# Cross-attention scores in a decoder layer: heads stacked in two halves of 64 partitions, score products in two row tiles

## The edit

The cross-attention stacks QS[1] and KS[1] become half as wide. Even heads lie in partitions 0 to 63 and odd heads in 64 to 127; within a half the blocks' rows are three partitions apart, and the last three rows of each half (61 to 63, 125 to 127) belong to the maxima. `half_scores` replaces `scores` for `c1` and `c2`: the product of an even head contracts over 61 or 64 rows of the lower half, and that of an odd head over the upper half, given by `tile_position`, alternating between the two and between two PSUM banks. The mask products stay whole, ahead of the eight. The order of heads within the projected rows changes for cross-attention (weights and biases are permuted on load; the biases are now loaded in their own order and permuted by two ScalarE copies). A stack is filled by six DMAs of half the size in place of three, and the maxima's rows by six DMAs per half pass in place of three. ScalarE's wait before it reuses a tile of parts goes by the write to DRAM, not by the stacks. The row maxima are written in a new order (L989).

```diff
--- before.py
+++ after.py
@@ -35,6 +35,8 @@
 NQ = 4
 QD = P // NQ
 HQ = H // NQ
+HALF = P // 2
+HG = H // 2
 NPV = NQ // 2
 VW = HD + 1
 NEXP = 8
@@ -64,6 +66,17 @@
 ST_STEP = ST_PAIR + 16
 ROW_STEP = 4
 ROW_AT = [0, 33, 64]
+
+
+HALF_STEP = 3
+HALF_AT = [0, 7, 14]
+KH = HALF - NSH
+
+
+def half_rows(c, g):
+
+    first = g * HALF + HALF_AT[c // 2]
+    return slice(first, first + (2 * HD - 1) * HALF_STEP + 1, HALF_STEP)
 
 
 def stack_rows(c, n):
@@ -170,8 +183,8 @@
         x2T = sb("x2T", [P, T])
         part = [sb(f"part{i}", [P, 3, T], BF16) for i in range(3)]
         rest = [sb(f"rest{i}", [P, T]) for i in range(2)]
-        QS = [sb(f"QS{i}", [KD2, HB * S], BF16) for i in range(2)]
-        KS = [sb(f"KS{i}", [KD2, HB * S], BF16) for i in range(2)]
+        QS = [sb("QS0", [KD2, HB * S], BF16), sb("QS1", [P, HB // 2 * S], BF16)]
+        KS = [sb("KS0", [KD2, HB * S], BF16), sb("KS1", [P, HB // 2 * S], BF16)]
         VA = [sb(f"VA{i}", [P, VW + NB * H * 2 * VW]) for i in range(2)]
         VA_head = [va[:, VW:VW + NB * H * 2 * VW].rearrange("p (b h d) -> p b h d", b=NB, h=H) for va in VA]
         ST = sb("ST", [P, HB // 2, ST_STEP])
@@ -202,7 +215,8 @@
         relx = OW[0:HD, 0:WPAD]
         relr = OW[0:HD, WPAD:2 * WPAD]
         relp = OW[0:HD, 2 * WPAD:2 * WPAD + 3 * WPAD // 2].bitcast(BF16).rearrange("d (p w) -> d p w", p=3)
-        brows = OW[0:NQ, 4 * WPAD:4 * WPAD + E]
+        brows = [OW[0:2, 4 * WPAD + a * E:4 * WPAD + (a + 1) * E] for a in range(2)]
+        bnat = [OW[0:2, 4 * WPAD + (2 + a) * E:4 * WPAD + (3 + a) * E] for a in range(2)]
         cmp_, cmp2 = (rest[i][:, 0:NB * NEXP * NEXP].rearrange("p (b e j) -> p b e j", e=NEXP, j=NEXP) for i in range(2))
         rank = sb("rank", [P, NB, NEXP])
 
@@ -213,6 +227,7 @@
         ld_w = [sem(f"ld_w{i}") for i in range(2)]
         ld_b = sem("ld_b")
         ld_br = sem("ld_br")
+        b_order = sem("b_order")
         ld_e = sem("ld_e")
         ld_rel = sem("ld_rel")
         ext_done = sem("ext_done")
@@ -425,6 +440,11 @@
                 rows = spread[4 * ch + SLOT[what]].rearrange("e (d h) t -> (e d) (h t)", h=H)
                 for c in range(0, NC, 2):
                     p = parts[c]
+                    if a:
+                        for g in range(2):
+                            sp.dma_start(dst[half_rows(c, g), :],
+                                         rows[p * HD:(p + 2) * HD, g * HG * T:(g + 1) * HG * T]).then_inc(stacked[what], 16)
+                        continue
                     sp.dma_start(dst[stack_rows(c, 2), :],
                                  rows[p * HD:(p + 2) * HD, :]).then_inc(stacked[what], 16)
 
@@ -432,6 +452,13 @@
 
                 sp.wait_ge(mp_step[a], 4 * (2 * ch + t) + 4)
                 for p in range(1, NSH):
+                    if a:
+                        for g in range(2):
+                            r = g * HALF + KH + p
+                            dst = QS[1][r:r + 1, t * HALF * QD:(t + 1) * HALF * QD]
+                            sp.dma_start(dst.rearrange("o (r i) -> o r i", i=QD),
+                                         MP[1][g * HALF:(g + 1) * HALF, p, t, :]).then_inc(shifted[1][t], 16)
+                        continue
                     dst = QS[a][KZ + p:KZ + p + 1, t * P * QD:(t + 1) * P * QD]
                     sp.dma_start(dst.rearrange("o (r i) -> o r i", i=QD), MP[a][:, p, t, :]).then_inc(shifted[a][t], 16)
 
@@ -563,19 +590,32 @@
                     return QS[1][0:kd, (h * NB + b) * S:(h * NB + b + 1) * S]
                 return QS[0][0:kd, h * NB * S:(h + 1) * NB * S].rearrange("k (q b) -> k q b", b=NB)[:, :, b]
 
-            def scores(s, a, kd, masked):
+            def half_scores(s, kd, masked):
+                ps, t = take_s(pe, s), s[2]
+                if masked:
+                    for g in range(2):
+                        nc.tensor.matmul(ps[:, g * BANK:(g + 1) * BANK], identb[:, :],
+                                         maskT[:, :, :].broadcast_to([P, 4, S]), start=True, stop=False,
+                                         skip_group_check=True)
+                for b in range(NB):
+                    c = (t * NB + b) * S
+                    for g in range(2):
+                        o = (g * NB + b) * S
+                        r = slice(g * HALF, g * HALF + kd)
+                        last = nc.tensor.matmul(ps[:, o:o + S], KS[1][r, c:c + S], QS[1][r, c:c + S],
+                                                start=not masked and b == 0, stop=b == NB - 1,
+                                                tile_position=(g * HALF, 0), skip_group_check=True)
+                last.then_inc(s_full, 1)
+
+            def scores(s, a, kd):
                 ps, t = take_s(pe, s), s[2]
                 for half in range(2):
-                    if masked:
-                        nc.tensor.matmul(ps[:, half * BANK:(half + 1) * BANK], identb[:, :],
-                                         maskT[:, :, :].broadcast_to([P, 4, S]), start=True, stop=False,
-                                         skip_group_check=True)
                     for j in range(NB):
                         h = 2 * t + half
                         c = (h * NB + j) * S
                         o = (half * NB + j) * S
                         last = nc.tensor.matmul(ps[:, o:o + S], KS[a][0:kd, c:c + S], queries(a, kd, h, j),
-                                                start=not masked and j == 0, stop=j == NB - 1, skip_group_check=True)
+                                                start=j == 0, stop=j == NB - 1, skip_group_check=True)
                 last.then_inc(s_full, 1)
 
             def shift_rows(s):
@@ -627,8 +667,9 @@
                     transposes(s, lambda b: xin[ch % 2][:, b, :])
                     if s == FIRST:
                         weights(0)
-                        pe.wait_ge(ld_b, 16 * 4)
-                        nc.tensor.transpose(ps_f[3][:, 0:NQ], brows, ident[0:NQ, 0:NQ]).then_inc(wt_ps, 1)
+                        pe.wait_ge(b_order, 2)
+                        nc.tensor.transpose(ps_f[3][:, 0:2], brows[0], ident[0:2, 0:2])
+                        nc.tensor.transpose(ps_f[3][:, 2:4], brows[1], ident[0:2, 0:2]).then_inc(wt_ps, 1)
                 elif what == "cT":
                     pe.wait_ge(ld_c, 16 * (ch + 1))
                     transposes(s, lambda b: cin[:, b, :])
@@ -672,7 +713,7 @@
                 elif what == "p1":
                     if t == 0:
                         pe.wait_ge(stacked["k"], 16 * NSTACK * (ch + 1))
-                    scores(s, 0, KZ, False)
+                    scores(s, 0, KZ)
                 elif what in ("m", "cm"):
                     maxima(s, int(what == "cm"))
                 elif what == "p2":
@@ -684,13 +725,13 @@
                 elif what == "c1":
                     if t == 0:
                         pe.wait_ge(c_pool, 9)
-                        pe.wait_ge(stacked["ck"], 16 * NSTACK * (ch + 1))
-                        pe.wait_ge(stacked["cq"], 16 * NSTACK * (ch + 1))
-                    scores(s, 1, KZ, True)
+                        pe.wait_ge(stacked["ck"], 16 * 2 * NSTACK * (ch + 1))
+                        pe.wait_ge(stacked["cq"], 16 * 2 * NSTACK * (ch + 1))
+                    half_scores(s, KH, True)
                 elif what == "c2":
                     if t % (NT // 2) == 0:
-                        pe.wait_ge(shifted[1][t // (NT // 2)], 16 * NSH * (ch + 1))
-                    scores(s, 1, KD2, False)
+                        pe.wait_ge(shifted[1][t // (NT // 2)], 16 * 2 * NSH * (ch + 1))
+                    half_scores(s, HALF, False)
                 elif what in ("pv", "cpv"):
                     a = int(what == "cpv")
                     pe.wait_ge(va_ready[a], ch + 1)
@@ -767,15 +808,25 @@
             for i in range(2, 4):
                 nc.scalar.dma_start(wnat[:, i, :], sw[i][0]).then_inc(ld_w[0], 16)
             for i, b in enumerate([sw[0][1], sw[1][1], cw[0][1], cw[1][1]]):
-                nc.scalar.dma_start(brows[i:i + 1, :].rearrange("o (d h) -> o d h", h=H),
-                                    b.rearrange("(o h d) -> o d h", o=1, h=H), allow_slow_non_contiguous=True).then_inc(ld_b, 16)
+                nc.scalar.dma_start(bnat[i // 2][i % 2:i % 2 + 1, :],
+                                    b.rearrange("(o e) -> o e", o=1)).then_inc(ld_b, 16)
+
+            act.wait_ge(ld_b, 16 * 4)
+            nc.scalar.copy(brows[0].rearrange("o (d h) -> o d h", h=H),
+                           bnat[0].rearrange("o (h d) -> o d h", h=H)).then_inc(b_order, 1)
+            nc.scalar.copy(brows[1].rearrange("o (d g i) -> o d g i", g=2, i=HG),
+                           bnat[1].rearrange("o (i g d) -> o d g i", g=2, i=HG)).then_inc(b_order, 1)
 
             def weights(a):
 
                 act.wait_ge(wt_ps, 5 * a + 4)
                 src = ps_s[a][:, 0:BANK].rearrange("p (w o) -> p w o", w=4)
```

(25 more changed lines are left out.)

## What the kernel has to compute

```python
def _layernorm(x, axis=-1, eps=1e-05):
    m = jnp.mean(x, axis=axis, keepdims=True)
    v = jnp.var(x, axis=axis, keepdims=True)
    return (x - m) / jnp.sqrt(v + eps)

# self-attention: x is (16, 128, 128), 16 heads of 8
attn1 = jnp.einsum('bhqd,bhkd->bhqk', q, k)
attn2 = jnp.einsum('bhqd,qkd->bhqk', q, rk2)          # rk2 = rel_k[clipped k - q]
attn = jax.nn.softmax((attn1 + attn2) / scale, axis=-1)
w1 = jnp.einsum('bhqk,bhkd->bhqd', attn, v)
w2 = jnp.einsum('bhqk,qkd->bhqd', attn, rv2)
out = (w1 + w2).transpose(0, 2, 1, 3).reshape(B, S, E) @ Wo.T + bo

# cross-attention: queries from x, keys and values from ctx, causal
scores = jnp.einsum('bhqd,bhkd->bhqk', q, k) / jnp.sqrt(jnp.float32(HEAD_DIM))
scores = jnp.where(jnp.tril(jnp.ones((t, t), dtype=bool)), scores, -jnp.inf)
weights = jax.nn.softmax(scores, axis=-1)
attn = jnp.einsum('bhqk,bhkd->bhqd', weights, v)
out = attn.transpose(0, 2, 1, 3).reshape(b, t, c) @ Wo.T + bo

# feed-forward: a shared expert and 8 routed ones (top 2 carry weight), gelu
mixed = jnp.einsum('ted,te->td', expert_out, weights)

x = _layernorm(x + self_attention(x))
x = _layernorm(x + cross_attention(x, ctx_1024))
x = _layernorm(x + feed_forward(x))
```

## The kernel as it stood

| what | value |
|---|---|
| time, median of 3 runs | 439.19 us (436.04 to 439.31) |
| profiled execution: span from first to last instruction | 436.2 us |
| mean granted TensorE clock in it | 0.942 of full speed |
| PE busy | 373.2 us, 86% of the span |
| PE weight loads busy | 277.8 us, 64% |
| VectorE busy | 303.7 us, 70% |
| ScalarE busy | 226.6 us, 52% |
| GpSimd busy | 79.9 us, 18% |
| chain that ended last | PE 57%, DVE 18%, DMA 9%, ACT 6%, issue 4%, SPq 3% |

### One profiled run, no edit

The page is one execution under the profiler, slowest core; times in us unless marked ns, Lnnn a source line. Parts: engine busy times, 40 slices in busy tenths (PEclk is TensorE's granted clock), DMA queues, the critical chain, the costliest instruction groups (busy, mean ns, idle before and its releaser), DMA issues.

```text
span 436.2 us, 11109 instructions
## 1 busy us (share of the span) xinstructions
PE 373.2 (86%) x4653; PEld 277.8 (64%) x4665; DVE 303.7 (70%) x632; ACT 226.6 (52%) x317; POOL 79.9 (18%) x92
## 2 busy tenths in 40 slices
PE   4584387766779999999999999998999989799992
PEld 2373146634556887868787877785686757566862
DVE  7519964388987678999946889978757586056334
ACT  3470174730258694457886843177974316744340
POOL 8920000120231002001340020034011103411001
PEclk9965589986989999999999999999999999999997
DMA  3645325532001430400015502103100400000000
GB/s 94 197 124 157 100 29 158 160 111 59 7 3 53 149 98 5 130 3 4 7 39 170 148 17 95 29 5 86 29 3 2 128 6 6 2 0 2 26 0 24
DMA packets 30988, 26.86 MB, mean 62 GB/s; under 512 B 12706, under 2 KB 30043, under 8 KB 30171
## 3 DMA queue, kind: packets, MB, share of 16 engines
q1 hardware_dynamic: 27610, 25.86, 21.5%
q10 hardware_dynamic: 3136, 0.27, 0.5%
q0 software_dynamic: 192, 0.03, 0.0%
HBM read 18.38 MB, written 7.35 MB: 59 GB/s over the span
## 4 chain that ended last, share of the span: by engine, by line
PE 57%; DVE 18%; DMA 9%; ACT 6%; issue 4%; SPq 3%; POOL 1%; POOLq 0%; DVEq 0%; ACTq 0%
PE ps_f L758 12%; PE ps_f L747 12%; PE ps_s L577 9%; PE ps_f L605 4%; DMA parts_by_head<-part 3%; PE ps_s L570 3%; DVE ST L1013 3%; PE ps_f L556 3%; PE ps_s L669 3%; DVE ST L982 3%; DVE MX L985 2%; PE ps_f L614 2%; DVE MX L989 2%; PE ps_f L545 2%; DMA QS<-parts_by_head 2%
## 5 line engine op out<-in xcount | busy, mean ns | idle before, releaser
L577 PE MATMUL ps_s<-QS,KS 125*128 125x128 bf16 (+1 forms) x768 | 78.5, 247 | 12.1 <-DVE ST L982 7.0
L577 PEld LDWEIGHTS ps_s<-QS,KS 125*128 125x128 bf16 (+1 forms) x768 | 63.6, 105 | 35.5 <-issue 11.0
L881 ACT ACTIVATE HT<-ps_f,hb 128x512 f32<-128x512 f32 x72 | 48.6, 688 | 65.2 <-PE ps_f L747 45.7
L758 PEld LDWEIGHTS ps_f<-w,HT 128*128 128x128 f32 x576 | 68.8, 192 | 7.0 <-issue 4.6
L758 PE MATMUL ps_f<-w,HT 128*128 128x128 f32 x576 | 71.8, 276 | 0.1
L747 PE MATMUL ps_f<-x2T,w 128*128 128x512 f32 x144 | 70.6, 601 | 0.0
L518 POOL TENSOR_SCALAR_AFFINE_SELECT PC<-PC 128x1024 f32<-128x1024 f32 x32 | 34.7, 1092 | 152.6 <-ACT PC L843 152.6
L836 ACT ACTIVATE ST<-ST 128x1024 f32<-128x1024 f32 x32 | 33.4, 1056 | 36.8 <-DVE ST L1013 36.2
L1099 DVE SCALAR_TENSOR_TENSOR acc<-ps_f,gw,acc 128x128 f32<-128x128 f32 x128 | 35.6, 340 | 20.2 <-PE ps_f L758 19.6
L843 ACT ACTIVATE PC<-ps_s 128x1024 f32<-128x1024 f32 x32 | 32.4, 1025 | 30.5 <-PE ps_s L577 26.5
L982 DVE TENSOR_TENSOR ST<-ps_s,ST 128x1024 f32<-128x1024 f32 x32 | 38.5, 1204 | 13.9 <-PE ps_s L577 13.8
(11 more groups left out here) (119 smaller groups left out, 498.8 us busy)
## 6 DMA issues: line engine op xcount, KB each, us to landing
parts_by_head<-part SPq DMA_DIRECT2D x16, 384.0 KB, 2.7
QS<-parts_by_head SPq DMA_DIRECT2D x24, 256.0 KB, 3.8
KS<-parts_by_head SPq DMA_DIRECT2D x24, 256.0 KB, 4.4
w<-in_L_ffn_rw SPq DMA_DIRECT2D x4, 512.0 KB
xin<-in_x SPq DMA_DIRECT2D x16, 64.0 KB, 2.4
cin<-in_ctx SPq DMA_DIRECT2D x4, 256.0 KB, 4.4
out_x<-acc SPq DMA_DIRECT2D x16, 64.0 KB, 1.8
RV<-rel_v_by_distance SPq DMA_DIRECT2D x1, 512.0 KB, 4.4
```

Of the source, the lines that this page charges most:

```text
L577: last = nc.tensor.matmul(ps[:, o:o + S], KS[a][0:kd, c:c + S], queries(a, kd, h, j), start=not masked and j == 0, stop=j == NB - 1, skip_ ...
L758: last = nc.tensor.matmul(ps[:, b * E:(b + 1) * E], HT[n % 2][:, f, b * S:(b + 1) * S], w2[:, e, f, :], start=f == 0, stop=f == NF - 1 and ...
L881: nc.scalar.activation(HT[n % 2][:, f, :], ps[:, :], ACT.Gelu, bias=hb[:, e, f:f + 1]).then_inc(ht_ready, 1)
```

## Forecast, written ahead of the run

TensorE was taken to mostly set the pace where cross-attention runs; about 4 us off for tiles, perhaps 1 us added for DMA issue and a fraction back from the bias load gave 3 to 4 us less, 435.5 us, range 427 to 444.

## On the chip

New time over old: 1.0067, so slower.

The changed kernel takes 440.59 us (median of 8 runs, 439.42 to 442.4), the kernel before 438.13 us (8 runs): ratio 1.0067, 95% interval 1.0037 to 1.0098. It is 0.4 to 1.0% slower. The profiled execution of the changed kernel is the longest of its eight (442.4 us), so what its trace loses, 4.4 us, is more than the 2.5 us between the medians.

What follows compares the result with a forecast made beforehand.

Steps and rivals of the forecast that it cites:

- perhaps 1 us in all: SyncE's added issue from twice the DMAs, in the few places where a stack ends a wait: perhaps 1 us lost.
- the bytes stay the same: Cross-attention stacks: their bytes do not change, though twice the DMAs cost SyncE more issue; no size given for the bytes.
- 0.22 us off a step: Cross-attention score products: if even and odd heads run side by side, a step's eight take 0.22 us less, 14 us over 64.
- 0.15 us for the changes of tiling around each visit: TensorE's tiling changes around cross-attention steps: 0.15 us per visit, from value products taking 1.04 us where 0.89 was reckoned.
- 0.1 us a step: Cross-attention score steps: 0.07 us left after the tiling charge, estimated 0.1 since successive steps share a visit; 6.5 us in all.
- 4 us of it on the path: Cross-attention score products: of the 6.5 us saved, about 4 us come off, as some steps wait for maxima or exponential.
- the prediction's own share on the path: Cross-attention score steps: 0.6 of the engine time gained or lost was taken to be on the path.
- The rival in the prediction: Score products: weight loads not side by side, visits add 9.6 us, 0.6 on the path, near 446 us; slower by over 1%: 0.22.
- The pace of 66 ns: Bias products with 64 columns moving: 16 took 1.05 us, 66 ns each, which could be the pace of weight loads.

## Afterwards

### Why the prediction was wrong

The prediction was 435.5 us, a gain of 3 to 4 us; the kernel became 0.67% slower. The range of 427 to 444 us held the time, the direction was missed.

**The main cause: twice the DMAs, issued one after another on SyncE.** The prediction charged "perhaps 1 us in all", and that for the stack fills only, where they end a wait; for the maxima's sets, doubled in the same diff, it had no term. With nothing but the doubled DMAs the kernel before became 1.22% slower (0.72 to 1.73%), 442.19 us beside 437.15. With only the maxima's DMAs doubled it became 0.47% slower (0.21 to 0.72%), about 2 us, and with only the stack fills doubled 0.21% (from 0.08% faster to 0.49% slower). So 1 us was not far off for the stacks; what failed is the term put at nothing, the maxima's, and both together came to about 5 us. The reason is in the chain of waits: each of these DMAs, of 4 KB or of 128 KB, holds SyncE's sequencer 0.5 to 0.6 us (medians 0.597 and 0.589), and the next starts behind it. That the bytes stay the same, with which the prediction began, does not help there. The sets of maxima stand between the two score passes, with a wait of TensorE right behind them; in the last one of the profiled execution the product started 3.8 us after the maxima were ready, where it had started after 2.7. TensorE's idle time in front of that product went from 0.73 to 2.16 us. Two more issues on SyncE are 1.2 us; from its first issue to the product the last set took 1.1 us more in the changed kernel, 1.5 with the maxima's DMAs doubled alone and 1.8 with all doubled. ScalarE's DMAs of the maxima were doubled along with SyncE's, and no run tells the two apart; the chain runs through SyncE's.

The Trainium skill, "DMA: Bandwidth & Descriptors", Rules for kernel authors, says of two transfers to disjoint halves of the partitions that one should not bother and use one transfer, since both share the same engines. The runs agree that the split does not pay. What they show in addition is the cost of the issue itself, 0.6 us on SyncE for each.

**The gain of the tiles was counted too high.** The change lets the products of two heads run in the lower and the upper 64 rows of the array. The prediction took 0.22 us off a step for products side by side, charged 0.15 us for the changes of tiling around each visit, kept 0.1 us a step and put 4 us of it on the path. The overlap is real: eight products hold the engine 0.33 us in place of 0.45, and the products start in pairs, 0.06 us from pair to pair. But the array changes its tiling twice in a visit, once in and once out, about 0.1 us each: the masks ahead of the products last 0.53 us in place of 0.44, and the products 0.33 in place of the 0.22 of four pairs. So the step with masks takes 0.86 us for 0.89, and a lone step without them gives back in the 16 records ahead of it (1.99 us for 1.84) what it saves itself (0.33 us for 0.45). Only steps in a row gain (two steps without masks, with the 16 records ahead of them, 2.43 us for 2.78). With nothing but the row tiles changed (each product leaving out half of its contraction), the kernel before took 0.9988 of its time (0.9961 to 1.0015): no difference that can be told, and less than the 4 us forecast. The size of the visit, 0.2 us in place of 0.15, is one term that was mis-sized; it had been inferred from one group of value products as a difference of 0.15 us. That halves the 0.1 us kept a step and leaves about 2 us by the prediction's own share on the path, where the interval allows 1.7 at most; what took the rest is not shown.

The Trainium skill, "TensorEngine Tiling (Array Packing)", Key Properties, states that changing the tiling mode drains the engine and that different tiles load weights and multiply in parallel. The traces agree with both, with about 0.2 us for a visit and pairs of products that start together.

**A lower clock with the row tiles had no term.** With nothing but the row tiles changed the mean granted clock was 0.933 of full speed in 12 executions, beside 0.943 in 26 of the kernel before, and 0.929 in the eight of the changed kernel; with the changed layout and DMAs but products over the whole array it was 0.941. By my estimate that is about 9 us more of the span at the lower of the two levels, and at most 4.6 us of TensorE's time. So the clock may have taken a part of what the tiles saved; that it did is not shown, as no run separates it.

**The rival in the prediction was the wrong one.** It had weight loads that cannot run side by side, with 446 us. The pairs that start together refute it: the loads of a step were done in 0.23 us. The pace of 66 ns that it took from the bias products (16 in 1.05 us at 24.27 us) was read in a stretch at the lower clock. Where the granted clock was 1.00, 32 of the same products took 0.95 us, 30 ns each; windows of PE (stretch, its length, busy us, instructions, granted clock, DMA share, GB/s) and a piece of the chain, kernel before:

```profile
24.00:25.40 1.40, 1.18 (x22) 0.50 0.69 187
150.00:160.00 10.00, 10.00 (x205) 1.00 0.62 175
...
152.11 0.95 PE ps_s L669 x32
```

The loss came by another road than the one named for it.

**In the profiled execution a stretch at the lower clock came on top.** After the 2.16 us of idle TensorE in front of the last set's product the granted clock was 0.50 of full speed (the 1.2 GHz level) until past 382 us, and the two groups of products behind it took 1.9 us each in place of 1.07. That is 2 us of the 4.4 us between the two profiled spans. With all DMAs doubled in the kernel before, the clock also read 0.53 at 380 to 382 us, after 2.54 us idle; with the maxima's DMAs alone doubled it stayed at 1.00, after 2.25 us idle. So the length of the wait alone does not decide it. The eight executions of the changed kernel had mean granted clocks of 0.918 to 0.936: the two at 0.936 were the shortest (439.42 and 439.68 us), those at 0.918 and 0.923 the two longest (441.89 and 442.40 us). The low stretch therefore seems not to come in all of them, and even the shortest is above the median of the kernel before.

**What stays open.** The contiguous bias load, the new order of heads and ScalarE's changed waits were not run alone; the kernel with all of these and the doubled DMAs, but whole-array products, took 442.59 us, and the kernel before with the doubled DMAs only 442.19 us, so nothing of them is seen together. The changed kernel is 0.67% slower where DMAs and tiles alone would give 1.1% together; the intervals overlap, so nothing need be behind that. Against the kernel before, the changed one with whole-array products took 1.0088 (1.0052 to 1.0123) and with row tiles 1.0067 (1.0037 to 1.0098), so the row tiles give back at most a small part there. A fill of both halves by one DMA was not tried on the chip.

### What to carry to other kernels

Count DMAs as well as bytes where a wait hangs on a set of them: here each cost 0.6 us of the issuing engine's sequencer, and going from two to four of them in each set on the path (with ScalarE's, from three to six) outweighed everything that a faster product gave. Before splitting short products into tiles, take the time between two starts, not the time of the products: 0.2 us for going into the tiling and out again ate the 0.22 us that four overlapped pairs save, and only steps in a row kept a gain. A longer wait on TensorE may be paid a second time by the clock behind it. And before a pace is taken from a row, read the granted clock of its stretch: the same products had a pace of 66 ns at 0.50 and of 30 ns at 1.00.

### What was not expected of the hardware

- Eight products in two row tiles held the engine 0.33 us whether they alternated between the tiles or four of one tile went ahead of four of the other; in the second case they started one by one, about 0.03 us apart.
- A DMA of 4 KB holds SyncE's sequencer as long as one of 128 or 256 KB, mostly 0.46 to 0.6 us each; the writes of the parts, 384 KB each, held it 0.38 us (median).
- With row tiles the mean granted clock was lower by about 0.01 of full speed, in 12 and in 10 executions of kernels that differ from the one before in their products alone.
- Doubling the stack fills moved the landing of the last stack, counted from the write of the parts, by 0.3 to 0.8 us only. In the changed kernel and in the one before with all DMAs doubled, the last DMA, half as large, landed 1.3 to 1.6 us sooner after its issue (2.98 and 2.67 us for 4.24).
